# How many deferred VectorE pieces are issued after each weight chunk of a feed-forward pass

### What does this kernel compute?

```python
# x: [8, 2048, 1024], one batch entry to a core
kv = x @ W.T;  K, V = kv[..., :1024], kv[..., 1024:]
x = layernorm(x + (x + softmax(x @ K^T + causal) @ V))
x_prev = x shifted by one token
xr = mu_r * x + (1 - mu_r) * x_prev
xk = mu_k * x + (1 - mu_k) * x_prev
r = sigmoid(xr @ W_r.T)
k = square(relu(xk @ W_k.T))
x = layernorm(x + (x + r * (k @ W_v.T)))
```

### What was edited?

The number of pieces taken after each chunk was two in every chain. It is now three in chain r, two in chain k and none in chain v. The order of the pieces in the queue stays.

```diff
@@ emit_chain, at the end of each of the 8 chunks @@
                 evac_fn(dck)
                 if pe_drip and dck == 2:
                     pe_drip.pop(0)()
-                for _ in range(2):
+                for _ in range(3 if name == "r" else 2 if name == "k" else 0):
                     if drip:
                         drip.pop(0)()
```

### What did one profiled run look like?

How to read it: one execution, slowest core, us unless ns; L and a number is a source line. 1 busy time by engine, 2 the same in 40 slices (tenths; PEclk the granted TensorE clock), 3 DMA queues, 4 the chain that set the end, 5 groups by cost and what they waited for, 6 DMA issues and landing times.

```text
span 1777.0 us, 17803 instructions; the slowest of 8 cores (1772.1 to 1777.0 us)
## 1 busy us (share of the span) xinstructions
PE 1466.5 (83%) x7000; PEld 706.5 (40%) x7000; DVE 776.3 (44%) x1141; ACT 256.3 (14%) x303; POOL 33.3 (2%) x36
## 2 busy tenths in 40 slices
PE   0999898888788899988886745979997999799894
PEld 0444387775333444444442112423343334334340
DVE  4233232224544343433334246656663664466343
ACT  3011000000000000000001111221332232222311
POOL 0112100000000000000000000000000000000000
PEclk9999999999899999999997867989998999899997
DMA  6322100000000000000000001222142224213411
GB/s 208 95 72 72 59 2 24 25 25 1 0 1 1 0 1 1 1 1 1 0 1 1 1 24 51 91 71 73 59 141 72 83 71 133 69 59 95 142 49 47
DMA packets 41874, 85.36 MB, mean 48 GB/s; under 512 B 2624, under 2 KB 19136, under 8 KB 41792
## 3 DMA queue, kind: packets, MB, share of 16 engines
q1 hardware_dynamic: 35200, 67.45, 12.3%
q10 hardware_dynamic: 4160, 8.39, 1.5%
q0 software_dynamic: 2432, 8.39, 1.4%
HBM read 71.64 MB, written 12.58 MB: 47 GB/s over the span
## 4 chain that ended last, share of the span: by engine, by line
PE 76%; DVE 14%; ACT 3%; DMA 3%; issue 3%; DVEq 0%; SPq 0%; ACTq 0%
PE psAB L722 26%; PE psV L432 12%; PE psAB L350 11%; PE psAB L311 10%; PE psAB L267 10%; PE psAB L522 2%; DMA X0F<-x 2%; ACT PS L383 1%; DMA WQ<-wvp 1%; DVE WFQB L699 1%; DVE X1F L513 1%; DVE T L800 1%; DVE TB L770 1%; PE psV L546 1%; DVE T L794 1%
## 5 line engine op out<-in xcount | busy, mean ns | idle before, releaser
L722 PE MATMUL psAB<-TB,WFQB 128*128 128x512 bf16 x2304 | 527.1, 392 | 96.0 <-DVE WFQB L699 58.4
L722 PEld LDWEIGHTS psAB<-TB,WFQB 128*128 128x128 bf16 x2304 | 229.7, 100 | 397.4 <-issue 146.4
L432 PE MATMUL psV<-VH,PT 128*128 128x512 bf16 x544 | 176.1, 422 | 27.4 <-DVE PT L417 27.4
L311 PE MATMUL psAB<-WQ,X0H 128*128 128x256 bf16 x1024 | 177.8, 282 | 24.7 <-DMA WQ<-wvp 24.7
L267 PE MATMUL psAB<-X0H,WQ 128*128 128x512 bf16 x512 | 154.8, 384 | 45.5 <-DVE WQ L245 45.5
L699 DVE SCALAR_TENSOR_TENSOR WFQB<-WFQB,WFQE 128x1024 bf16<-128x1024 bf16 x96 | 117.1, 1223 | 162.1 <-ACT WFQB L695 160.2
L311 PE MATMUL psAB<-WQ,X0L 128*128 128x256 bf16 x512 | 144.3, 282 | 0.0
L695 ACT CAST WFQB<-WFQE 128x1024 bf16<-128x1024 f32 x96 | 99.8, 1041 | 237.8 <-PE psAB L722 237.3
L383 ACT ACTIVATE PS<-psAB,NEGM 128x512 f32<-128x512 f32 x40 | 27.1, 685 | 696.9 <-DVE NEGM L374 696.9
L350 PE MATMUL psAB<-KH,X0H 128*128 128x512 bf16 x320 | 121.3, 379 | 0.0
L350 PE MATMUL psAB<-KL,X0H 128*128 128x512 bf16 x320 | 121.3, 379 | 0.0
(11 more groups left out here) (142 smaller groups left out, 1163.5 us busy)
## 6 DMA issues: line engine op xcount, KB each, us to landing
WFQE<-wtr SPq DMA_DIRECT2D x32, 512.0 KB, 3.5
WFQE<-wtk SPq DMA_DIRECT2D x32, 512.0 KB, 3.6
WFQE<-wtv SPq DMA_DIRECT2D x32, 512.0 KB, 3.5
X0F<-x SPq DMA_DIRECT2D x4, 2048.0 KB, 12.6
y<-X1F ACTq DMA_DIRECT2D x4, 2048.0 KB, 10.1
WQE<-wat SPq DMA_DIRECT2D x8, 512.0 KB, 4.1
FSW<-wat POOLq DMA_DIRECT2D x8, 512.0 KB, 4.1
WQ<-wvp SPq DMA_DIRECT2D x8, 512.0 KB, 4.7
```

Of the source, the lines that this page charges most:

```text
L311: t.matmul(psAB.ap()[:, bank * 512: bank * 512 + 256], xw[:, cc, 1 + tc * 128: 1 + (tc + 1) * 128], WQ16[:, cc * 2 + wr, :], start=first, ...
L432: first=first, last=last, n6=n6: t.matmul(psV.ap()[:, dh * 512:(dh + 1) * 512], ptsb[:, pofs:pofs + 128], vw[:, kc, dh * 512:(dh + 1) * 51 ...
L722: t.matmul(psAB.ap()[:, bank * 512:(bank + 1) * 512], WFQB4[:, cc, s, wrow * 128:(wrow + 1) * 128], TB3[rhs_tb][:, cc, xofs: xofs + 512], ...
```

### How long did it take before?

| | us |
|---|---|
| median of 2 runs | 1859.3 |
| lowest and highest | 1800.14, 1918.45 |
| profiled execution, its time | 1778.77 |
| its span (slowest core) | 1777.0 |
| spans of the 8 cores | 1772.1 to 1777.0 |
| PE busy | 1466.5 (83%) |
| DVE (VectorE) busy | 776.3 (44%) |
| ACT (ScalarE) busy | 256.3 (14%) |

### What did the forecast say?

TensorE was taken to bound the four feed-forward passes; at most 4 us saved, less about 0.5 us given back per pass, nets 1 to 2 us. Forecast 1783 us, as executions scatter above the profiled 1778.8 us; range 1768 to 1835 us.

### What happened to the run time?

Change in run time: -0.42%.

| | before | after |
|---|---|---|
| median, us | 1780.51 (42 runs) | 1774.13 (43 runs) |
| ratio | | 0.9958, 95% interval 0.9944 to 0.9973 |
| span of the profiled execution, us | 1777.0 | 1773.0 |
| its PE busy, us | 1466.5 | 1464.1 |
| its DVE busy, us | 776.3 | 775.9 |

The change made the kernel 0.42% faster, 7.5 us by the ratio and 6.4 us by the medians. The 1859.3 us in the table of before was the median of two runs that had fallen high; over 42 runs the kernel before takes 1780.5 us.

What follows compares the result with a forecast made beforehand.

Steps and rivals of the forecast that it cites:

- The direction and the mechanism: Feed-forward passes: cast and residual of one chunk fall into neighbouring chunks, ending TensorE's wait; net 1 to 2 us faster.
- the base: Whole kernel: forecast of 1783 us set above the profiled execution's 1778.8 us, since executions scatter upward from it.
- 1.00 us in each of four passes: Chain r: TensorE's wait for the split behind cast and residual goes, up to 1.00 us a pass, at most 4 us.
- The waits: Matmuls of the four passes: 96.0 us waited, 58.4 us for the split, the rest from casts between the chains.
- the give-back: Chain r: residual, copy and output piece take 6.6 us, next chunks 5.4 against 5.30 us; about 0.5 us lost each pass.
- The worst case: VectorE saturates in r, some four chunks a pass wait 1 us, output store holds ScalarE's copy: some 16 us, 1795 us.
- The large waits stay: Squares of k and end of v: the large waits have the same two or no pieces behind them as before.

### Why was the prediction right, and where its terms were off?

Each of the four passes has three chains of matmuls (r, k, v) of eight chunks, and each chunk needs a weight block that VectorE has completed, the split. Between splits VectorE takes small pieces of deferred work from a queue; the change takes three instead of two of them after each chunk of r.

**The main cause.** In passes 2 to 4 of the kernel before, VectorE ran the cast of xk (2.29 us) and its residual (4.42 us) one after the other in chain r, ahead of the split of a weight block for which TensorE was already due. TensorE stood still for 1.16 us beyond the regular step from chunk to chunk. Three pieces to a chunk put the two operations into neighbouring chunks with a split between them, and the wait went: 3 x 1.16 = 3.5 us of the 4.9 us by which the four passes became shorter (645.7 to 640.8 us); the kernel took 0.9958 of its time before (0.9944 to 0.9973). With a single piece taken one chunk earlier in the later passes and all else as before, the passes took 640.9 us and the kernel 0.997 of its time before (0.9959 to 0.9981). With three pieces to a chunk but both operations in front of one split again, the wait was back, at 2.0 us in each of the three passes as a copy of 0.69 us stood there too, and the passes took 651.1 us; of these 10.3 us more than in the changed kernel 6.5 us were gaps and 3.8 us matmuls at the lower clock.

**The direction and the mechanism were right.** The prediction read them from a timeline: two long operations, a split right behind them, 1.00 us of idle TensorE. It forecast 1 to 2 us faster and 1783 us; the medians moved by 6.4 us, to 1774.1 us. Its range of 1768 to 1835 us is ten times as wide as that gain, so a time within it says little; what supports the mechanism are the runs. Beside the size of the gain, the base was off: the prediction added some 5 us because single runs lay above the profiled execution (1778.8 us), and the kernel before takes 1780.5 us over 42 runs, so that only 2 us of that were due.

**"1.00 us in each of four passes" was three times 1.16 us.** The first pass had no such wait. Its splits stood 8.14 us apart around the cast and the residual, as in the later passes, but a pair of broadcast matmuls (2.0 us) stood between its sixth and seventh chunk of r and covered the late split. From the timeline of the kernel before:

```profile
1112.54 1.23 DVE L699 SCALAR_TENSOR_TENSOR WFQB<-WFQB,WFQE 128x1024 bf16<-128x1024 bf16 x1 [2.63 <-ACT WFQB L695]
...
1120.68 1.23 DVE L699 SCALAR_TENSOR_TENSOR WFQB<-WFQB,WFQE 128x1024 bf16<-128x1024 bf16 x1 [0.17 <-DVE TB L663]
1121.09 1.12 PE L595 MATMUL psV<-A1R,ONESR 1*128 1x512 f32 x2
1122.06 1.01 PE L597 MATMUL psT<-B1R,ONESR 1*128 1x512 f32 x2
1123.01 20.89 PE L722 MATMUL psAB<-TB,WFQB 128*128 128x512 bf16 x96
```

That the sum was nearly the same, at most 4 us forecast and 3.5 us measured, is chance: one pass too many, and a wait taken 0.16 us too short.

**The waits were read a little loosely.** Of the 58.4 us laid to the split, 29.9 us are the one wait ahead of the first pass, which the change cannot reach. The rest of the 96.0 us, 30.4 and 7.1 us, which the prediction gave to casts between the chains, is laid to the residuals of the squares of k and of the next pass's operand, each of which follows a cast. Neither changes the forecast.

**The term that was off was the give-back, and with it the size of the gain.** The prediction took 0.5 us off again in each pass, 2 us in all, as the residual is followed by the copy and an output piece and as three pieces and a split need more time than a chunk. The second half of that is true: VectorE's splits followed each other every 5.33 us where a chunk takes 24 x 0.216 = 5.18 us (the 5.30 us of the chain of waits holds the modelled end of the last matmul). But it reached TensorE nowhere in the three later passes. The residual fell into the chunk ahead of which TensorE does the broadcasts of the second layer norm, 2.0 us, and that lent VectorE more than it lost. How much can be estimated from the distance of two splits around the long operations. In the second pass of the kernel before it was 8.14 us, from this split to the one at 1293.91 us, and TensorE stood still for 1.16 us:

```profile
1285.77 1.23 DVE L699 SCALAR_TENSOR_TENSOR WFQB<-WFQB,WFQE 128x1024 bf16<-128x1024 bf16 x1 [4.64 <-ACT WFQB L695]
```

So a distance of 8.14 - 1.16 = 6.98 us would have cost nothing there. The other kernels fit. With the single piece taken earlier the distance was 6.60 us and cost nothing. With cast, residual and copy together it was 9.00 us and cost 2.0 us where TensorE had no broadcasts to do meanwhile; with the same order on VectorE and the 2.0 us of broadcasts in front of the next chunk, it cost nothing. In the changed kernel the distance around the residual is 7.93 us (1279.34 to 1287.27 us), so without the broadcasts an estimated 0.95 us would have been waited for there in each later pass, more than the 0.5 us that the prediction took off. No run took the broadcasts away from the changed kernel itself. In the first pass the full VectorE did show: a gap of 0.83 us in chain k, 0.6 us above the regular one, against 0.9 us saved in chain v, so that its gaps shrank by 0.3 us only.

**The worst case, saturation with 1 us for each of four chunks, was far too large.** With three pieces to a chunk and both long operations in front of one split, VectorE had no slack left, and each chunk behind them cost 0.15 us (a gap of 0.37 us instead of 0.22 us). The store of the output moved 12 us forward, to 1304 us in the second pass, and held nothing up.

**"The large waits stay" was right.** The gap in the middle of k stayed at 3.34 to 3.37 us in the second and third pass, the one ahead of v at 7.99 us, that in the middle of v at 3.60 us in the second.

**What the prediction did not have is the clock.** 1.1 us of the 4.9 us are chunks that ran for a shorter time at the lower granted level, 1.2 GHz. In the trace a chunk behind one of the long gaps (3.3 to 8.0 us) mostly starts with matmuls 0.43 us apart and ends with 0.216 us (6.3 to 7.9 us for the chunk in place of 5.0 us between its first and last start). Behind the 16.6 us between two passes, in which TensorE does 32 narrow matmuls for sums and stands idle for 2.4 us, this happens sometimes, too. The Trainium skill, "TensorE: Matmul & The Clock Gate", section "What's actually happening", says that the throttled state is the default and that activity releases it. The trace agrees: the two levels in the records are 0.5 and 1.0, and in the passes of the kernel before and of the changed one the lower one begins during such a wait or at most 1.2 us behind its end, and ends once matmuls have run again. The same page gives N / 2.4 GHz plus about 2.5 ns between starts, 215.7 ns for 512 columns (section "Wait — 56ns, not 53.3ns?"), and the trace agrees with 0.216 us.

How much of the 1.1 us is earned by the change is open. With the three pieces in the first pass alone, that pass was 1.9 us shorter and the next 1.9 us longer, nearly all of it at the lower clock, and the kernel took 1.0001 of its time before (0.999 to 1.0011). So the 1.9 us of the changed kernel's first pass, 0.3 us in the gaps and 1.6 us at the lower clock, are not counted as a gain of their own. Nor are the 1.5 to 2.6 us located that lie between the 4.9 us of the passes and the 6.4 to 7.5 us of the measured times, which are those of the slowest core.

### What carries over to other kernels?

When side work is fed to an engine in pieces, look at which pieces stand between two deliveries that TensorE waits for, not at how many are served: one shift of one piece, so that the two longest were parted by a delivery, gave as much as the faster service. Count as slack everything TensorE does between the chunks, since a pair of small broadcasts of 2.0 us hid operations that cost 2.0 us elsewhere. And when a change is worth a few microseconds, take waits and time at the lower clock apart before judging it, because the total of one kernel can hide either.

### What was not expected of the hardware?

Two kernels with three pieces to a chunk and both long operations in front of one uncovered split (after the fifth chunk of r in one, after the fourth in the other) had nearly the same gaps in passes 2 to 4 (85.4 and 85.9 us) and the same work of VectorE (247.8 us), and took 479.5 and 472.4 us there, and 1785.48 and 1777.74 us in all, on the same chip. The 7.1 us are the chunks behind the waits: they ran 21.1 us above the full rate in one and 13.6 us in the other, with mean granted clocks of 0.94 and 0.96. That is more than the change under study moved. It is no scatter: the six cores with complete records gave the same length of each pass to 0.1 us, and eight of ten times of one kernel and seven of ten of the other lie within 3 us of each other. In a third kernel a first pass that was 1.9 us shorter was followed by a second one that was 1.9 us longer. What sets the pattern wasn't settled.
